# Operand stacks built on chip and row maxima of two query halves in one instruction, in the first attention of a four-stage kernel

## The edit

The scratch in DRAM is gone. A quad's key operand (`kst`, 128x512) and query operand are put together on the chip: two matmuls each with a 0/1 matrix (`emat`) place a high and a low fp32r part of 8 dimensions into 4 x 32 rows, ScalarE copies them out, and GpSimd makes four query operands (`q4`), in each of which the rows of the other heads are zero. Both the matmuls for the maxima and the scores proper take these operands, now with all 128 rows and in fp32r. The maxima of both query halves of a head go to two neighbouring banks, and one reduction takes both. The row of maxima still goes by DMA, now into `q4`. The preparation is reordered: all of x is normed at once, bias loads go out from ScalarE's queue, the weights are transposed through one bank (two before), and the projections of batches 2 and 3 stand ahead of that.

```diff
-            def stacked(b):
-                k = b % 2
-                for s, have in enumerate((a_p0, a_p1, g_p2)):
-                    sp.wait_ge(have.sem, b + 1)
-                    sp.dma_start(scr[b][:, s, :, :], parts[:, k, s, :]).then_inc(s_part.sem, 16)
-                sp.wait_ge(s_part.sem, s_part.after(b, 48))
...
-                    sp.dma_start(kq[m * w:(m + 1) * w, b, :, 0:NC_],
-                                 scr[b].rearrange("h s d n -> (s d) h n")[:, :, 0:NC_]).then_inc(s_kq[b].sem, 16)
...
             def maxima_row(q):
                 sp.wait_ge(a_rows0.sem, q + 1)
-                sp.dma_start(kq[SR:SR + 1, b, v:H:NQUAD, NC_:NK], mrow0[:, q % 2, :]).then_inc(s_mrow.sem, 16)
+                sp.dma_start(q4[MAXROW:MAXROW + 1, q % SLOTS, :, :].bitcast(F32), mrow0[:, q % 2, :]).then_inc(s_mrow.sem, 16)
...
+            for q in range(AQ):                                     # GpSimd
+                pool.wait_ge(a_qst.sem, q + 1)
+                if q >= SLOTS:
+                    pool.wait_ge(e_st0.sem, e_st0.after(q - SLOTS + 1, 0))
                 for v in range(QUAD):
-                    ins = pool.tensor_scalar(qmr[:, b, v, :], kf[:, k, NC_:NK], mk4[:, v:v + 1], None, ALU.mult)
+                    pool.tensor_scalar(q4[:, q % SLOTS, v, :], qst[:, q % 2, :], rmask[:, v:v + 1], None,
+                                       ALU.mult).then_inc(g_q4.sem, 1)
...
+            def stack_q(q):                                         # ScalarE
+                act.wait_ge(e_qst.sem, q + 1)
+                if q >= 2:
+                    act.wait_ge(g_q4.sem, g_q4.after(q - 1, 0))
+                copy(qst[:, q % 2, :], bank(Q_BANK[q])[:, 0:NQ]).then_inc(a_qst.sem, 1)
+
+            def stack_k(q):
+                act.wait_ge(e_kst.sem, q + 1)
+                if q >= SLOTS:
+                    act.wait_ge(e_st0.sem, e_st0.after(q - SLOTS + 1, 0))
+                ident_of(kst[:, q % SLOTS, :], bank(K_BANK[q]), onecol).then_inc(a_kst.sem, 1)
...
                     exp0(4 * q)
                     if q + 1 < AQ:
                         rows_out(q + 1)
+                    if ahead:
+                        stack_q(q + SLOTS - 1)
                     exp0(4 * q + 1)
                     if turning:
                         oT_out(q // NQUAD - 1)
-                        exp0(4 * q + 2)
+                    if ahead:
+                        stack_k(q + SLOTS - 1)
+                    exp0(4 * q + 2)
+                    if q >= 1:
                         o0_out(q - 1)
-                    else:
-                        if q >= 1:
-                            o0_out(q - 1)
-                        exp0(4 * q + 2)
                     exp0(4 * q + 3)
...
-            def row_max0(q, n):                                     # VectorE
-                m = 8 * q + n
-                dve.wait_ge(e_max0.sem, m + 1)
-                if n == 0 and q >= 2:
+            def row_max0(q, v):
+                dve.wait_ge(e_max0.sem, e_max0.after(q, v + 1))
+                if v == 0 and q >= 2:
                     dve.wait_ge(e_rows0.sem, q - 1)
-                dve.tensor_reduce(mx0[:, q % 2, n % 2, n // 2:n // 2 + 1], bank(4 + m % 3), AX,
+                dve.tensor_reduce(mx0[:, q % 2, :, v], bank(4, 2).rearrange("p (t k) -> p t k", t=TQ), AX,
                                   ALU.max).then_inc(d_max0.sem, 1)
...
+            def stack_mm(o, hi, lo, kind, v):                       # TensorE
+                mm(o, emat[:, kind, v, :], hi, True, False)
+                return mm(o, emat[:, kind + 1, v, :], lo, False, True)
...
+            def row_max0(q, v):
+                m = QUAD * q + v
+                if v == 0:
+                    pe.wait_ge(a_kst.sem, q + 1)
+                pe.wait_ge(g_q4.sem, m + 1)
+                if m >= 1:
+                    pe.wait_ge(d_max0.sem, m)
+                for t in range(TQ):
+                    ins = mm(bank(4 + t), q4[:, q % SLOTS, v, t * P:(t + 1) * P], kst[:, q % SLOTS, :])
+                ins.then_inc(e_max0.sem, 1)
...
                 for k in range(TC):
-                    ins = mm(bank(2 * (n % 2), 2)[:, k * NQ:(k + 1) * NQ], kq[0:SR + 1, b, h, k * P:(k + 1) * P],
-                             kq[0:SR + 1, b, h, NC_:NK])
+                    ins = mm(bank(2 * (n % 2), 2)[:, k * NQ:(k + 1) * NQ], kst[:, q % SLOTS, k * P:(k + 1) * P],
+                             q4[:, q % SLOTS, r, :])
...
                 scores0(4 * q)
+                maxima(0)
                 if q + 1 < AQ:
                     rows0(q + 1)
-                maxima(0)
+                if stacking:
+                    stack_q(q + SLOTS - 1)
                 scores0(4 * q + 1)
+                maxima(1)
+                if stacking:
+                    stack_k(q + SLOTS - 1)
...
                     if q >= 1:
                         values0(q - 1)
                     scores0(4 * q + 2)
-                    maxima(4)
+                    maxima(2)
                     if q >= 1:
                         outputs0(q - 1)
                     scores0(4 * q + 3)
-                    maxima(6)
+                    maxima(3)
```

More of the change, by code:

```diff
@@ L71, in flamingo @@
     AQ = B * NQUAD
-    PR0 = 7
+    PR0 = 8
+    SLOTS = 4
     G1 = B * NPAIR
@@ L113, in flamingo @@
         ctx_all = sb("ctx_all", [P, B * TC, P])
[L114 to L117, removed]
+        stats = sb("stats", [P, B * TQ, 6])
+        moments = sb("moments", [P, B * TQ, 2])
+        rs_small = tuple(sb(n, [P, B * TQ]) for n in ("rs_v", "rs_y", "rs_t"))
+        rs_wide = tuple(sb(n, [P, 2 * TK * H]) for n in ("rw_v", "rw_y", "rw_t"))
         lg = sb("lg", [P, TQ, E])
@@ L232, in flamingo @@
         s_ctx = [signal(f"s_ctx{b}") for b in range(B)]
-        s_part, s_mrow = signal("s_part", 48), signal("s_mrow", 16)
-        s_kq = [signal(f"s_kq{b}") for b in range(B)]
-        s_ones = [signal(f"s_ones{n}") for n in range(3)]
+        s_mrow = signal("s_mrow", 16)
         s_out = signal("s_out", 16)
-        g_const, g_zero, g_v0, g_cols, g_cen, g_ones = (
-            signal(n) for n in ("g_const", "g_zero", "g_v0", "g_cols", "g_cen", "g_ones"))
+        g_const, g_zero, g_v0, g_cols, g_cen, g_emat = (
+            signal(n) for n in ("g_const", "g_zero", "g_v0", "g_cols", "g_cen", "g_emat"))
         e_wT, a_wT, a_tanh, d_cols = signal("e_wT"), signal("a_wT"), signal("a_tanh"), signal("d_cols")
@@ L407, in _ @@
             ]
-            assert (len(first), len(bias), len(raw_loads), len(small)) == (
-                FIRST_LOADS, BIAS_LOADS, RAW_LOADS, SMALL_LOADS)
-            def tokens(b):
+            assert (len(first), len(raw_loads), len(small)) == (FIRST_LOADS, RAW_LOADS, SMALL_LOADS)
+            for b in range(B):
                 sp.dma_start(x_of(b), x_v[b]).then_inc(s_x[b].sem, 16)
+            for b in range(2):
                 sp.dma_start(ctx_of(b), ctx_v[b]).then_inc(s_ctx[b].sem, 16)
-            tokens(0)
             for to, of in first:
                 sp.dma_start(to, of).then_inc(s_first.sem, 16)
-            tokens(1)
-            for to, of in bias:
-                sp.dma_start(to, of).then_inc(s_bias.sem, 16)
+            for b in range(2, B):
+                sp.dma_start(ctx_of(b), ctx_v[b]).then_inc(s_ctx[b].sem, 16)
+            for to, of in raw_loads:
+                sp.dma_start(to, of).then_inc(s_raw.sem, 16)
             sp.wait_ge(g_zero.sem, 1)
@@ L578, in ident_of @@
                 return act.activation(to, of, ACT.Identity, bias=bias, scale=scale)
+            W = t_in
+            bias = [
+                (bcol_raw[:, 0:1], column(W["L0_xattn_bq"])),
+                (bcol_raw[:, 1:2], column(W["L0_xattn_bkv"][0:P])),
+                (bv0[:, :], row(W["L0_xattn_bkv"][P:2 * P], P)),
+                (gcols[:, 0:1], per_dim(W["L0_xattn_k_gamma"])), (gcols[:, 1:2], per_dim(W["L0_xattn_k_beta"])),
+                (gcols[:, 2:3], per_dim(W["L0_xattn_q_gamma"])), (gcols[:, 3:4], per_dim(W["L0_xattn_q_beta"])),
+            ]
+            assert len(bias) == BIAS_LOADS
+            for to, of in bias:
+                act.dma_start(to, of).then_inc(s_bias.sem, 16)
             act.wait_ge(e_wT.sem, 1)
@@ L582, in _, with prep_context @@
             act.wait_ge(e_wT.sem, 2)
-            copy(bcols[:, :], bank(7)[:, 0:2]).then_inc(a_wT.sem, 1)
+            copy(bcols[:, :], bank(7)[:, BANK - 2:BANK]).then_inc(a_wT.sem, 1)
             act.wait_ge(a_wT.sem, 2)
-            def prep_turned(b):
-                k = b % 2
+            def prep_context(b):
                 act.wait_ge(e_ctxT.sem, b + 1)
@@ L590, in prep_turned, with prep_tokens @@
                     act.wait_ge(e_v0.sem, b - 1)
[L591 to L595, removed]
+                copy(ctxT[:, b % 2, :], bank(3 * (b % 2))).then_inc(a_ctxT.sem, 1)
+            def prep_tokens(n):
+                act.wait_ge(e_xT0.sem, n + 1)
```

(183 more changed lines are left out.)

247 lines of the change are left out of this document (107 added, 140 removed).

## The computation

```python
def _L0_xattn_ref(x, y, Wq, bq, Wkv, bkv, q_gamma, q_beta, k_gamma, k_beta, Wproj, bproj):
    ...
    q = _layernorm(q, q_gamma, q_beta) * SCALE
    k = _layernorm(k, k_gamma, k_beta)
    attn = jax.nn.softmax(jnp.einsum('bhnd,bhmd->bhnm', q, k), axis=-1)
    out = jnp.einsum('bhnm,bhmd->bhnd', attn, v)
    out = out.transpose(0, 2, 1, 3).reshape(B, N, C)
    return out @ Wproj.T + bproj
...
x = x + jnp.tanh(g_xattn[0]) * _L0_xattn_ref(_layernorm(x, axis=-1), ctx_1024, ...)
x = x + jnp.tanh(g_ffn[0]) * _L0_ffn_ref(_layernorm(x, axis=-1), ...)
x = x + jnp.tanh(g_xattn[1]) * _L1_xattn_ref(ctx_1024, _layernorm(x, axis=-1), ...)
x = x + jnp.tanh(g_ffn[1]) * _L1_ffn_ref(_layernorm(x, axis=-1), ...)
```

## Where the time went without the edit

| what | before |
|---|---|
| median of 3 runs | 964.08 us |
| the profiled execution, its time / its span | 962.42 us / 960.7 us |
| TensorE busy, whole span | 790.6 us (82%) |
| first score matmul of the first attention | 91.6 us |
| last quad's output left for the next stage | about 291 us |
| stretch 96 to 144 us: TensorE busy, granted clock | 21.5 us of 48, 0.54 |
| one period of a quad in the steady stretch | about 11.1 us (a batch of 4 quads: 44.4 us) |
| VectorE maximum over 128x512 / over 128x1024 (the latter of the second attention) | 0.687 us / 1.22 us |
| operands from scratch (`kq<-scr`) / to scratch (`scr<-parts`) | 48 / 12 DMAs |

### Its profile

One profiled execution on the slowest core, in us unless ns is written; L12 is line 12 of the kernel. 1 busy time (PEld: TensorE's weight loads), 2 busy tenths in 40 slices (PEclk: granted clock), 3 DMA queues, 4 the chain that ended last, 5 costly groups with the idle time before them and its releaser, 6 DMA issues.

```text
span 960.7 us, 13961 instructions
## 1 busy us (share of the span) xinstructions
PE 790.6 (82%) x5494; PEld 548.7 (57%) x5494; DVE 570.4 (59%) x1212; ACT 348.4 (36%) x506; POOL 255.3 (27%) x160
## 2 busy tenths in 40 slices
PE   5275359999996889987999799988999784998896
PEld 4252124444445677764766567666767552777685
DVE  5544224454526887866867777777766766254343
ACT  3242123454452333362454344433544431302200
POOL 3245000000000001053555345554564644001100
PEclk9675556676777999998999999998999988899998
DMA  5264640000004000300000000000000000000000
GB/s 130 38 114 78 123 74 2 1 0 1 2 1 175 1 1 1 88 1 1 1 2 2 1 1 2 1 1 1 2 1 2 1 1 1 1 6 1 5 6 6
DMA packets 37041, 21.02 MB, mean 22 GB/s; under 512 B 12504, under 2 KB 35688, under 8 KB 36848
## 3 DMA queue, kind: packets, MB, share of 16 engines
q1 hardware_dynamic: 36976, 20.13, 9.9%
HBM read 17.14 MB, written 2.88 MB: 21 GB/s over the span
## 4 chain that ended last, share of the span: by engine, by line
PE 60%; DVE 19%; SPq 6%; issue 6%; DMA 4%; ACT 3%; POOL 1%; POOLq 0%; ACTq 0%; DVEq 0%
PE ps L1435 59%; SPq L449 3%; DVE mx L1024 3%; DVE rs_t L907 2%; DVE o L1244 2%; DMA scr<-parts 2%; DMA kq<-mrow 1%; DVE pmax L1228 1%; ACT v L575 1%; SPq L427 1%; DVE stats L922 1%; DVE rs_y L918 1%; PE ps L1446 1%; DVE ysum L1345 1%; SPq L445 1%
## 5 line engine op out<-in xcount | busy, mean ns | idle before, releaser
L1435 PE MATMUL ps<-p,v 128*64 128x256 f32 (+1 forms) x1280 | 154.8, 474 | 18.5 <-ACT mrow L575 15.0
L786 ACT ACTIVATE p<-ps 128x1024 f32<-128x1024 f32 x96 | 96.4, 1026 | 135.1 <-PE ps L1435 135.1
L1024 DVE TENSOR_REDUCE mx<-ps 128x1 bf16<-128x512 f32 x128 | 81.7, 687 | 103.9 <-PE ps L1435 92.9
L1435 PE MATMUL ps<-kqh 64*128 64x256 f32 (+1 forms) x640 | 107.2, 369 | 41.8 <-DVE pmax L1228 32.4
L1435 PEld LDWEIGHTS ps<-p,v 128*64 128x64 f32 (+1 forms) x1280 | 73.5, 149 | 84.9 <-issue 37.1
L549 POOL TENSOR_TENSOR acc<-p 128x1024 f32<-128x1024 f32 x32 | 75.8, 2369 | 124.8 <-ACT p L786 124.8
L552 POOL TENSOR_TENSOR acc<-acc,p 128x1024 f32<-128x1024 f32 x32 | 76.0, 2375 | 109.7 <-ACT p L786 109.7
L1435 PEld LDWEIGHTS ps<-kqh 64*128 64x128 f32 x640 | 60.1, 194 | 67.5 <-DVE pmax L1228 35.2
L1228 DVE TENSOR_REDUCE pmax<-ps 128x2 f32<-128x1024 f32 x64 | 78.3, 1223 | 28.4 <-PE ps L1435 26.7
L673 ACT ACTIVATE p<-ps 128x1024 f32<-128x1024 f32 x64 | 65.1, 1024 | 74.3 <-PE ps L1435 54.9
L1435 PE MATMUL ps<-kr,qmr 32*128 32x512 f32 x128 | 63.2, 596 | 12.6 <-DVE mx L1024 11.4
(11 more groups left out here) (249 smaller groups left out, 1452.4 us busy)
## 6 DMA issues: line engine op xcount, KB each, us to landing
kq<-scr SPq DMA_DIRECT2D x12, 384.0 KB
scr<-parts SPq DMA_DIRECT2D x12, 192.0 KB, 2.9
kq<-scr SPq DMA_DIRECT2D x36, 64.0 KB
w<-in_L_ffn_W_dram SPq DMA_DIRECT2D x1, 2048.0 KB, 12.0
wt<-in_L_ffn_W_dram SPq DMA_DIRECT2D x4, 512.0 KB, 6.6
ctx_all<-in_ctx_dram SPq DMA_DIRECT2D x4, 256.0 KB, 3.1
raw_kv<-in_L_xattn_Wkv_dram SPq DMA_DIRECT2D x1, 1024.0 KB, 5.0
raw<-in_L_ffn_B_dram SPq DMA_DIRECT2D x9, 64.0 KB
```

Of the source, the lines that this page charges most:

```text
L786: act.activation(p1[:, g % 2, u, :], bank(2 * (n % 2), 2), ACT.Exp, scale=SCALE1).then_inc(a_exp1.sem, 1)
L1024: dve.tensor_reduce(mx0[:, q % 2, n % 2, n // 2:n // 2 + 1], bank(4 + m % 3), AX, ALU.max).then_inc(d_max0.sem, 1)
L1435: return pe.matmul(o, lhsT, rhs, start=start, stop=stop)
```

## Expected

Stacking through DRAM was taken to bound the first attention until about 138 us, then TensorE; 65 us, 16 quads of 10.8 us and 6 us of tail end it 47 us earlier, so 914 us, range 888 to 938 us.

## On the chip

Change in run time: -4.0%.

The changed kernel takes 923.91 us (median of 4 runs, 923.09 to 924.33) against 962.73 us: a ratio of 0.9597, 95% interval 0.957 to 0.9623.

A forecast was written before the change was run, and what follows sets the result against it.

The forecast's parts named there:

- The clock stays low: Steady stretch of the first attention, slower case: a low TensorE clock helps push a quad to 14 us.
- the way to slower: First attention: low clock, stacking and single-buffered maxima give 14 us quads, preparation to 75 us; kernel 978 us; chance slower 0.04.
- The first scores at 65 us: Start of the first attention: without the DRAM round trip, first scores come at about 65 us, 26 us earlier.
- The second stall disappears: First attention, 96 to 144 us: the stretch with TensorE idle for over half the time goes away.
- A quad of 10.8 us: Steady stretch of the first attention: a quad takes about 10.8 us including new waits, against 11.1 us before.
- The new waits: Per quad: TensorE waits for a 1.22 us reduction, the output copy behind a 1.03 us exponential; together 1 us allowed.
- The end at 244 us: First attention's end: 65 us, 16 quads of 10.8 us and 6 us of tail give 244 us, against 291 us.
- The later stages are untouched: After the first attention: nothing changes, so the 47 us gained there carries to the kernel's 914 us.

## Afterwards

### Why the prediction was right, and where it was wrong

The prediction was 914 us with a range of 888 to 938 us; measured were 923.9 us. The direction and the end of the first attention came out as said (244 us said, 244.4 us measured with the last update of 0.48 us). The terms behind that number were wrong both ways and cancelled, which was luck, and one step on the later stages was missing. Its sum, 47 us off 964 us, also gives 917 us and not 914 us; the last 3 us have no term.

**Main cause, as the runs show it.** The maxima matmuls now use all 128 rows of the array instead of 32, and with that the granted clock of the steady stretch went from a mean of 0.69, between its two levels of 0.50 and 1.00, to 1.00. With only those matmuls narrowed again, the changed kernel took 967.5 us instead of 923.9 us and the clock was 0.72. With only those matmuls widened (they then sum over the four heads of a quad, with number and columns unchanged), the kernel before took 930.5 us instead of 962 to 964 us and the clock was 1.00. The widening is worth 36 to 52 us of the first attention, whichever way the rest is done. The second cause is the on-chip stacks with the new preparation: 18 us with narrow maxima and 33 us with full ones. The single reduction over two banks costs 19 to 22 us of that stage; with it undone the kernel took 892.4 us. Added up along one path, the stage's gain of 47.7 us is 36.5 us from the widening, 33.2 us from the stacks and 22.0 us lost to the joint reduction. In time, the stacks show at the start (the output of the second quad came 39.6 us earlier), and the widening in the quads, where it pays for the work and the waits that the stacks add.

Of two kernels the busier one was not the one with the higher clock: that before was busy for 67.9 of 72 us and was granted 0.69 in the steady stretch, that after was busy for 53.5 of 72 us and was granted 1.00. In the two one-line experiments, too, the engine was busy for longer at the lower clock (64.2 against 53.5 us, and 67.9 against 61.3 us); what each edit changed was how many rows a matmul used.

**The clock stays low (in the way to slower): it did not.** It is 1.00 from 96 to 240 us. That it goes with the rows of the maxima matmuls no row of the kernel before had shown; the two one-line experiments do (0.72 with 32 rows in the kernel after, 1.00 with 128 in the kernel before).

**The first scores at 65 us: wrong by 16 us.** They started at 80.6 us. The preparation was over in time, with the first maxima matmul at 61.1 us. The prediction named one stack, four GpSimd products and one small DMA ahead of the first scores and gave the maxima no time at all. Those of two quads, eight pairs of matmuls, stand there, at a granted clock of 0.50, and each pair waits for the reduction of the one before: 2 x 0.60 + 1.24 us and a hand-over, 2.6 us apiece.

**The second stall disappears: right.** TensorE was busy 21.5 us between 96 and 144 us before and 37.1 us after.

**A quad of 10.8 us, hardly less than 11.1 us: the sum is near, what it is made of is not.** The 11.1 us were the mean of a batch of four quads; measured on the same footing were 10.3 us, and 10.0 us for a quad in which no batch is turned. Without the 1 us allowed for waits, 10.8 us leave 9.8 us of work. No run shows that term: TensorE as a whole is busy for 7.6 us a quad (53.5/72 of 10.3 us). By the busy time of their groups, which overlap each other, the scores took 2.8 us a quad, the maxima 2.7 us, the values 1.9 us and the four stacking matmuls 1.5 us. The times that were read from the earlier trace rows hold for the mean clock of 0.69 and could not be carried over: the same 32 matmuls of the values took 3.64 us before, at a granted clock of 0.50, and take 1.93 us now, at 1.00. The new waits, allowed 1 us, measured 2.17 us: 1.25 us for the reduction over two banks and 0.92 us for the output copy. The two are not independent: with only the copy moved ahead of the exponential the quad fell from 10.0 to 9.8 us. With the reduction split into two it fell to 9.0 us.

**The end at 244 us: right by errors that cancel.** The start came 16 us late. The quads and the tail took 163 us (243.9 - 80.6) where 179 us had been allowed (16 x 10.8 + 6). Some 8 of these 16 us are the shorter quad (16 x 0.5 us); the rest lies in the first quads and the tail and was not taken apart.

**The later stages are untouched: their instructions were, their time was not.** They took 677.9 us against 669.1 us: 2.6 us more in the first feed-forward (110.1 against 107.5 us between the last updates of x), 6.3 us more in the second attention (450.0 against 443.7 us) and nothing in the second feed-forward. From the end of the first attention on, TensorE was busy for 588.8 us against 581.7 us, with the same work, so matmuls ran longer. The dips of the granted clock lie elsewhere than before, one of them at 0.74 from 504.4 to 524.4 us; that they account for the whole 8.8 us is not shown. In the five other kernels with those same later stages they took 668.6 to 675.5 us, with no order that follows the change, and the runs of one and the same kernel lie up to 8.8 us apart (889.9 to 898.7 us, with the reductions bank by bank). What sets where the dips fall was not isolated; this part stays open.

**The way to slower** rested on a low clock with 14 us a quad. That mechanism is real: with the maxima matmuls narrowed to 32 rows the changed kernel was granted 0.72, took 13.1 us a quad (13.6 us as the mean of a batch of four) and was slower than the kernel before by half a per cent. It did not occur because the change itself lifts the clock.

### What to carry to other kernels

Before a sum is made from matmul rows, read for each row at which of the two clocks (0.50 and 1.00 here) it ran, by a stretch of its own or by the same instruction elsewhere; a mean clock of 0.69 with the engine busy 94% of the time was here the sign that matmuls with few rows kept the clock down for part of the time, and letting them use all rows, the others filled with zeros, is one line to try. An instruction that takes two banks at once also frees them at once: where the producer waits for exactly these banks, two smaller instructions that cost 12% more time ended the stage 22 us earlier. List what stands ahead of the first useful result piece by piece, each with its number: here eight pairs of maxima were left out. Compare a period with one of the same kind: the mean of a batch of four quads lies above a plain quad by 0.3 us in the kernel after and by 0.8 us in the one before (11.1 against 10.3 us).

### What was not expected of the hardware

- Matmuls with 128 rows of which 96 hold zeros in one operand raised the granted clock from 0.72 to 1.00, with the same useful work. At a granted clock of 1.00 a pair of them took 0.63 or 0.70 us (158 to 168 us of the kernel after) and a pair with 32 rows 0.72 or 0.74 us (193.2 to 195.5 us of the kernel before).
- The mean clock stayed at 0.69 with TensorE busy 94% of the time, and at 1.00 with it busy 74%.
- Four fp32r score matmuls of 128 rows took 0.62 to 0.74 us at a granted clock of 1.00 (158 to 168 us of the kernel after), little more than four bf16 ones of 73 rows (0.60 to 0.67 us, 192.6 to 196 us of the kernel before, granted clock 0.97).
- The reduction of 1024 columns took 1.23 us (the kernel after) and two of 512 took 1.37 us (with the reductions bank by bank): 0.14 us more for two instructions.
